# Minimum and maximum per routing tile: work moved between engines and a lookup in three bf16 parts, in a two-layer kernel

## The edit

The minima and maxima of tiles 0 to 11 are taken in three batches of four, on VectorE after slots 12, 13 and 15 (`tile_range`), and the masking that spreads them over 64 columns moves to GpSimd (`early_edges`). VectorE does tiles 12 and 13 and the reduction over the 14 tiles in the drain. In the drain tile 15's attention output goes ahead of the early extremes, tile 15's scale, shift and sign product (`affine`) and its mask go from GpSimd to VectorE. The lookup of minimum and maximum takes bf16 one-hots (`oh_cast` on ScalarE) and the values split into three bf16 parts, which are added as they are read from PSUM. The spline's rounding has fused steps. Placement is done by VectorE for tiles 0 to 9 and by 24 activations of ScalarE for tiles 10 to 15, and all additions to x are VectorE's.

```diff
-OUT_DVE, OUT_POOL = ((0, 4), (4, 8), (8, 10)), ((10, 13), (13, 16))
+OUT = ((0, 4), (4, 8), (8, 10), (10, 13), (13, 16))
+OUT_ACT = 10
...
+        ohTb = sb("ohTb", [NTILE, NT, P], BF16)
+        tmb = sb("tmb", [NTILE, 6], BF16)
+        tmr = sb("tmr", [NTILE, 2])
...
-            for i in range(3):
-                for name, pieces in (("out_dve", OUT_DVE), ("out_pool", OUT_POOL)):
-                    if i < len(pieces):
-                        n0, n1 = pieces[i]
-                        sp.wait_ge(sem[name], i + 1)
-                        sp.dma_start(ov[:, n0:n1, :], outb[:, n0:n1, :]).then_inc(sem["out_stored"], 16)
-            sp.wait_ge(sem["out_stored"], 5 * 16)
+            for i, (n0, n1) in enumerate(OUT):
+                sp.wait_ge(sem["out_dve"], i + 1)
+                sp.dma_start(ov[:, n0:n1, :], outb[:, n0:n1, :]).then_inc(sem["out_stored"], 16)
+            sp.wait_ge(sem["out_stored"], len(OUT) * 16)
...
+            def early_edges(q, part):
+
+                n0, n1 = 4 * q, 4 * q + 4
+                done = 2 * q + part
+                w = [P, 4, NTILE]
+                dst = (low, high)
+                if part == 0:
+                    pool.wait_ge(sem["tmm_ready"], q + 1)
+                    nc.gpsimd.tensor_scalar(bigm[:, n0:n1, :], oh[:, n0:n1, :], -BIG, BIG, ALU.mult, ALU.add)
+                    for i in range(2):
+                        last = nc.gpsimd.tensor_tensor(dst[i][:, n0:n1, :], oh[:, n0:n1, :],
+                                                       tmm[:, n0:n1, i:i + 1].to_broadcast(w), ALU.mult)
+                else:
+                    pool.wait_ge(sem["edge_steps"], done)
+                    for i in range(2):
+                        last = nc.gpsimd.tensor_tensor(dst[i][:, n0:n1, :], dst[i][:, n0:n1, :], bigm[:, n0:n1, :],
+                                                       (ALU.add, ALU.subtract)[i])
+                last.then_inc(sem["edge_steps"], 1)
+
             for s in range(NT):
                 slot(s)
-            for s in range(NT, NT + 4):
+                if s == 13:
+                    early_edges(0, 0)
+                if s == 14:
+                    early_edges(0, 1)
+                if s == 15:
+                    early_edges(1, 0)
+                    early_edges(1, 1)
+            for s in range(NT, NT + 3):
                 if live(s - 4):
                     route_mask(s - 4)
-                if live(s - 3):
+                if s - 3 < NT - 1:
                     scale5(s - 3)
                     shift5(s - 3)
                     signs(s - 3)
@@ -506,6 +532,10 @@
                 if live(s - 2):
                     rstd("ln4", ve4[:, 0:1], rs4[:, 0:1], s - 2)
                     rstd("ln5", ve4[:, 1:2], rs4[:, 1:2], s - 2)
+                if s == NT:
+                    early_edges(2, 0)
+                    early_edges(2, 1)
+            add4(NT - 1)
...
-            pool.wait_ge(sem["delta_ready"], 1)
-            for i, (n0, n1) in enumerate(OUT_POOL):
-                place(nc.gpsimd, n0, n1).then_inc(sem["place_pool"], 1)
-                pool.wait_ge(sem["place_pool"], i + 1)
-                nc.gpsimd.tensor_tensor(outb[:, n0:n1, :], outb[:, n0:n1, :],
-                                        xall[:, n0:n1, :], ALU.add).then_inc(sem["out_pool"], 1)
...
+            def oh_cast(g):
+                act.wait_ge(sem["ohT_ready"], g + 1)
+                nc.scalar.copy(ohTb[:, 4 * g:4 * g + 4, :], ohT[:, 4 * g:4 * g + 4, :]).then_inc(sem["ohTb_ready"], 1)
...
             slot(0, NT)
-            route_sign(14)
             for g in range(4):
                 look_out(g)
+            route_sign(14)
+            for g in range(3):
+                oh_cast(g)
             route_sign(15)
             oh_out(3)
+            oh_cast(3)
             look_out(4)
             look_out(5)
+            act.wait_ge(sem["delta_ready"], 1)
+            for n in range(OUT_ACT, NT):
+                for j in range(SLICE):
+                    last = nc.scalar.activation(outb[:, n, :].rearrange("p (t j) -> p j t", j=SLICE)[:, j, :], oh[:, n, :],
+                                                ACT.Copy, scale=delta[:, n, j:j + 1])
+                last.then_inc(sem["place_act"], 1)
...
+            pe.wait_ge(sem["ohTb_ready"], 4)
             pe.wait_ge(sem["mm_ready"], 1)
             for n in range(NT):
-                last = mm(bankA[:, 2 * n:2 * n + 2], ohT[:, n, :], table[:, ROW - 2:ROW], start=True, stop=True)
+                last = mm(bankA[:, 6 * n:6 * n + 6], ohTb[:, n, :], tmb[:, :], start=True, stop=True)
             last.then_inc(sem["mmt_psum"], 1)
...
+            def tile_range(n0, n1):
+                V.tensor_reduce(tmm[:, n0:n1, 0], xs[:, n0:n1, :], AX, ALU.min)
+                V.tensor_reduce(tmm[:, n0:n1, 1], xs[:, n0:n1, :], AX, ALU.max).then_inc(sem["tmm_ready"], 1)
+
+            def affine(t):
+                v.wait_ge(sem["xn5_ready"], t + 1)
+                v.wait_ge(sem["xf_ready"], t)
+                V.tensor_tensor(wk3[:, :], xn5, gam[:, :], ALU.mult).then_inc(sem["gamma_done"], 1)
+                v.wait_ge(sem["gamma_done"], t + 1)
+                v.wait_ge(sem["xf_masked"], t)
+                V.tensor_tensor(xf, wk3[:, :], bet[:, :], ALU.add).then_inc(sem["xf_ready"], 1)
+                v.wait_ge(sem["xf_ready"], t + 1)
+                V.tensor_tensor(wk1, xf, sig[:, :], ALU.mult).then_inc(sem["sgn_prod"], 1)
+
+            def route_mask(t):
+                v.wait_ge(sem["onehot_ready"], t + 1)
+                V.tensor_tensor(wk4[:, :].rearrange("p (n j) -> p n j", j=SLICE),
+                                xf.rearrange("p (n j) -> p n j", j=SLICE),
+                                oh[:, t, :].unsqueeze(2).to_broadcast([P, NTILE, SLICE]),
+                                ALU.mult).then_inc(sem["xf_masked"], 1)
...
             for s in range(NT):
                 slot(s, s)
+                if s in (12, 13, 15):
+                    n1 = min(4 * (s - 11), 12)
+                    v.wait_ge(sem["slice_ready"], n1)
+                    tile_range(n1 - 4, n1)
...
-            route_slice(13)
-            v.wait_ge(sem["slice_ready"], EARLY)
-            extremes(0, EARLY, (low[:, 0:EARLY, :], high[:, 0:EARLY, :]))
-            for i, (src, op) in enumerate(((low, ALU.min), (high, ALU.max))):
-                step(V.tensor_reduce(edge[:, i, 2, :], src[:, 0:EARLY, :].rearrange("p n t -> p t n"), AX, op))
             den_inverse(15, 0)
             den_inverse(15, 1)
             normalize(15)
-            route_tiles(14)
-            route_sums(14)
-            route_cluster(14)
+            route_slice(13)
             residual(15)
-            route_key(14)
             v.wait_ge(sem["x3_ready"], NT)
             norm_bn("ln4", 15)
+            norm_aggr("ln4", 15)
+            norm_var("ln4", 15)
+            v.wait_ge(sem["slice_ready"], EARLY)
+            extremes(EARLY - 2, EARLY, (low[:, EARLY - 2:EARLY, :], high[:, EARLY - 2:EARLY, :]))
+            ln4_apply(15)
+            route_tiles(14)
+            ln5_bn(15)
+            route_sums(14)
+            norm_aggr("ln5", 15)
+            route_cluster(14)
+            norm_var("ln5", 15)
+            route_key(14)
             route_best(14)
-            norm_aggr("ln4", 15)
             route_onehot(14)
-            norm_var("ln4", 15)
-            ln4_apply(15)
-            ln5_bn(15)
-            norm_aggr("ln5", 15)
-            norm_var("ln5", 15)
             ln5_apply(15)
+            affine(15)
+            v.wait_ge(sem["edge_steps"], 6)
+            for i, (src, op) in enumerate(((low, ALU.min), (high, ALU.max))):
+                step(V.tensor_reduce(edge[:, i, 2, :], src[:, 0:EARLY, :].rearrange("p n t -> p t n"), AX, op))
             route_slice(14)
             route_tiles(15)
             route_sums(15)
@@ -1687,6 +1752,7 @@
             route_key(15)
             route_best(15)
             route_onehot(15)
+            route_mask(15)
             route_slice(15)
...
-            V.tensor_reduce(table[:, ROW - 2:ROW - 1], bankC[0:NTILE, 0:P], AX, ALU.min)
-            V.tensor_reduce(table[:, ROW - 1:ROW], bankC[0:NTILE, P:2 * P], AX, ALU.max).then_inc(sem["mm_ready"], 1)
+            whole = table[:, ROW - 2:ROW]
+            step(V.tensor_reduce(whole[:, 0:1], bankC[0:NTILE, 0:P], AX, ALU.min))
+            step(V.tensor_reduce(whole[:, 1:2], bankC[0:NTILE, P:2 * P], AX, ALU.max))
+            settle()
+            step(V.tensor_copy(tmb[:, 0:2], whole))
+            settle()
+            step(V.tensor_tensor(tmr[:, :], whole, tmb[:, 0:2], ALU.subtract))
+            settle()
+            step(V.tensor_copy(tmb[:, 2:4], tmr[:, :]))
+            settle()
+            V.tensor_tensor(tmb[:, 4:6], tmr[:, :], tmb[:, 2:4], ALU.subtract).then_inc(sem["mm_ready"], 1)
             v.wait_ge(sem["mmt_psum"], 1)
-            step(V.tensor_copy(mmt[:, :, :].rearrange("p n a -> p (n a)"), bankA[:, 0:2 * NT]))
```

(28 more changed lines are left out.)

## What the kernel has to compute

```python
def layer1_ffn(x, gamma, beta, bases, slopes, output_scale):   # 2048 tokens of 256 channels
    xf = layernorm(x) * gamma + beta                # xf: (2048, 256)
    # signs of xf against the signs of the slopes give each token a cluster of 8
    # tiles and in it one tile of 64 (4 channels each): tile_idx
    ...
    x_slice = jnp.take_along_axis(xf, tok_dims, axis=1)      # the tile's 4 channels
    tok_min = x_slice.min(axis=1)
    tok_max = x_slice.max(axis=1)
    onehot = tile_idx[None, :] == jnp.arange(NUM_TILES)[:, None]
    tile_min = jnp.where(onehot, tok_min[None, :], jnp.inf).min(axis=1)   # over all tokens
    tile_max = jnp.where(onehot, tok_max[None, :], -jnp.inf).max(axis=1)
    mn = tile_min[tile_idx][:, None]
    mx = tile_max[tile_idx][:, None]
    u = jnp.clip((x_slice - mn) / (mx - mn + 1e-08), 0.0, 1.0 - 1e-06)
    gi = jnp.clip((u * GRID).astype(jnp.int32), 0, GRID - 1)
    b = spline_bases[tile_idx[:, None], j, gi]
    s = spline_slopes[tile_idx[:, None], j, gi]
    x_local = (u - gi.astype(u.dtype) / GRID) * GRID
    delta = (b + s * x_local) * output_scale[tile_idx][:, None]
    out = jnp.zeros_like(xf).at[jnp.arange(N)[:, None], tok_dims].set(delta)
    return x + out.reshape(B, S, D)
```

## The kernel as it stood

| | |
|---|---|
| Time, median of 3 runs | 603.88 us (601.68 to 605.89) |
| The profiled execution: its time, its span | 604.63 us, 602.7 us |
| Busy share PE / DVE / ACT / POOL | 80% / 77% / 50% / 38% |
| 543 to 571 us: busy PE, DVE, ACT, POOL | 7.96, 21.56, 4.21, 10.45 us |
| 571 to 579 us: busy PE, DVE | 7.14, 0.69 us |
| 588.4 to 600.2 us: busy DVE, POOL | 11.62, 10.24 us |
| Granted TensorE clock, 500 to 543, 543 to 571, after 571 us | 1.00, 0.58, 0.50 |
| One POOL TENSOR_TENSOR of 128x256; one small dependent DVE step of the spline, from start to start | 0.73 us; 0.20 to 0.26 us |
| DVE, start of tile 15's first reciprocal; end of its last instruction | 553.75 us; 600.12 us |
| Chain that ended last: PE / DVE / issue / ACT / POOL | 50% / 20% / 10% / 8% / 6% |

### Its profile

One profiled execution on the slowest core, in us unless ns is written; L12 is line 12 of the kernel. 1 busy time (PEld: TensorE's weight loads), 2 busy tenths in 40 slices (PEclk: granted clock), 3 DMA queues, 4 the chain that ended last, 5 costly groups with the idle time before them and its releaser, 6 DMA issues.

```text
span 602.7 us, 12126 instructions
## 1 busy us (share of the span) xinstructions
PE 483.9 (80%) x4490; PEld 298.9 (50%) x4490; DVE 461.4 (77%) x1030; ACT 302.4 (50%) x507; POOL 227.7 (38%) x333
## 2 busy tenths in 40 slices
PE   4778997999889765746999999999999998883340
PEld 3567684776767533413455544544454444442230
DVE  4468878767787764475679999999999999759558
ACT  1212443444453434415677877877877775661100
POOL 4000000000000013135556777777778863333326
PEclk9776988979999978755999999999999999996555
DMA  8921010100101002032333343333333422000004
GB/s 278 320 64 35 2 36 1 35 25 10 35 0 36 27 1 78 27 104 89 112 104 91 104 114 99 108 115 104 95 114 111 113 79 65 2 2 1 0 1 139
DMA packets 48225, 43.28 MB, mean 72 GB/s; under 512 B 4333, under 2 KB 44461, under 8 KB 48045
## 3 DMA queue, kind: packets, MB, share of 16 engines
q1 hardware_dynamic: 39213, 36.29, 20.2%
q10 hardware_dynamic: 8960, 6.29, 3.7%
HBM read 27.73 MB, written 14.68 MB: 70 GB/s over the span
## 4 chain that ended last, share of the span: by engine, by line
PE 50%; DVE 20%; issue 10%; ACT 8%; POOL 6%; DMA 5%; SPq 1%; POOLq 0%; DVEq 0%; ACTq 0%
PE bank L1024 12%; DVE lookf L1405 9%; PE big L889 8%; PE twin L856 3%; PE twin L845 3%; PE big L1007 3%; DMA scr<-parts 2%; PE twin L797 2%; DMA KS<-scr 2%; PE bank L947 2%; PE twin L804 2%; PE bank L956 2%; PE bank L814 2%; PE big L983 2%; PE twin L1007 1%
## 5 line engine op out<-in xcount | busy, mean ns | idle before, releaser
L384 POOL TENSOR_TENSOR rs<-ve,halfneg 128x1 f32<-128x1 f32 (+1 forms) x64 | 38.5, 601 | 272.0 <-DVE ve L1214 192.0
L1405 DVE TENSOR_REDUCE lookf<-big 128x4 bf16<-128x1024 f32 x85 | 102.3, 1216 | 21.5 <-PE big L983 20.9
L657 ACT ACTIVATE PB<-big 128x1024 f32<-128x1024 f32 x86 | 88.0, 1024 | 23.4 <-PE big L1007 22.1
L1024 PE MATMUL bank<-PB,VZ 128*32 128x256 f32 x1024 | 82.3, 389 | 2.0 <-ACT PB L657 2.0
L1024 PE MATMUL bank<-PB,OZ 128*32 128x256 f32 x1024 | 79.7, 379 | 0.0
L1405 DVE TENSOR_REDUCE lookf<-twin 128x4 bf16<-128x1024 f32 x43 | 52.3, 1216 | 6.9 <-PE twin L983 6.4
L889 PE MATMUL big<-PB,xhT 128*128 128x416 f32 x128 | 51.2, 546 | 0.0
L657 ACT ACTIVATE PB<-twin 128x1024 f32<-128x1024 f32 x42 | 43.1, 1025 | 12.9 <-PE twin L1007 12.1
L1024 PEld LDWEIGHTS bank<-PB,OZ 128*32 128x32 f32 x1024 | 35.3, 110 | 20.0
L585 ACT ACTIVATE outf<-big,aGh 128x832 f32<-128x832 f32 x16 | 15.2, 953 | 57.1 <-PE big L889 52.4
L397 POOL TENSOR_TENSOR wattn<-wattn,cos 128x256 f32<-128x256 f32 x32 | 23.5, 735 | 41.7 <-ACT wattn L622 41.2
(11 more groups left out here) (200 smaller groups left out, 1058.4 us busy)
## 6 DMA issues: line engine op xcount, KB each, us to landing
scr<-parts SPq DMA_DIRECT2D x32, 192.0 KB, 2.3
QS<-scr SPq DMA_DIRECT2D x32, 192.0 KB
KS<-scr SPq DMA_DIRECT2D x32, 192.0 KB
scr<-parts SPq DMA_DIRECT2D x32, 128.0 KB, 2.3
kT<-in_ctxT ACTq DMA_DIRECT2D x16, 128.0 KB, 2.4
vb<-in_ctx ACTq DMA_DIRECT2D x16, 128.0 KB, 2.7
PB<-in_slopes_row SPq DMA_DIRECT2D x1, 2048.0 KB, 9.3
cst<-in_ctx ACTq DMA_DIRECT2D x16, 128.0 KB, 2.7
```

The costliest lines, as they stand in the source:

```text
L384: nc.gpsimd.tensor_tensor(rs, ve, halfneg[:, 0:w], ALU.pow).then_inc(sem[name + "_rstd"], 1)
L657: nc.scalar.activation(PB[:, k, :], buf.rearrange("p s n -> p (s n)"), ACT.Exp, scale=float(HC) ** -0.5).then_inc(sem["exp_ready"], 1)
L1024: last = mm(AV[32 * g:32 * g + 32, den * D:(den + 1) * D], OZ[:, at:at + 32] if den else VZ[u][:, st * 4 + g, at:at + 32], PB[:, 4 * half ...
L1405: V.tensor_reduce(col, buf.rearrange("p a (i n) -> p a i n", i=2), AX, ALU.max).then_inc(sem["max_ready"], 1)
```

## Forecast, written ahead of the run

From about 543 us on, nothing was taken to overlap the last tile's chain of routing, lookup, spline and placement. Terms of -5.3, -3.8, -0.3, -3.1 and +0.4 summed to -12.1, so 591.8 us, between 587.5 and 596.5.

## Timing with the edit

The edit saved 2.6% of the run time.

The changed kernel takes 587.55 us (median of four runs, 584.27 to 589.85) beside 604.78 us for the kernel before (median of four, 601.68 to 605.89; the 603.88 us on record before were the median of three of them). The ratio is 0.9739, with a 95% interval of 0.9699 to 0.9778: faster. The profiled execution took 589.85 us, with a span of 588.0 us.

What follows compares the result with a forecast made beforehand.

Steps and rivals of the forecast that it cites:

- the drain: After tile 15's attention output: spreading leaves VectorE and the 3.21 us reduction goes behind tile 15's affine, -5.3 us.
- the lookup of minimum and maximum: On TensorE after the drain: 16 bf16 passes of some 2.1 us replace 32 float32 passes of 7.0 us, -3.8 us net.
- the placement: Last stage: VectorE without GpSimd beside it takes 8.3 us in place of 11.7, -3.1 us with the final stores.
- the spline's rounding: Between lookup and placement: fused spline steps give -0.3 us.
- GpSimd's last batch: In the drain: some 4 us on GpSimd, delaying the reciprocal root that tile 15 needs.
- The splitting steps: In the lookup: four dependent VectorE steps of 0.24 us each; with a wider PSUM read they give 1.1 us back.
- the stores: At the kernel's end: the final stores may queue behind one another, counted within the placement's -3.1 us.
- The 0.4 us set aside for the batches in slots 13 to 15: Before the drain: the batches fall into GpSimd's gaps but may slow VectorE, +0.4 us.

## Looking back

### Why the prediction came out as it did

The kernel became faster because four stretches behind the last tile's attention became shorter, in a chain beside which little else runs. They are the drain (6.0 us of the 14.7 between the two spans), the lookup of minimum and maximum (5.5), the placement (3.8, of which the last store gives 0.75 back) and the spline's rounding (0.3). The prediction named these and had the direction; it said 591.8 us, and 587.55 were measured, inside the range of 587.5 to 596.5 by 0.05 us. Its four runs spread over 5.6 us, so that the number fell inside is luck; the direction and three of the four terms are not.

The drain was forecast at -5.3 us and gave -5.97. The argument was that tile 15 no longer waits for the early extremes, that their last reduction still stands before its sign sums, and that GpSimd's last batch delays its reciprocal square root. It held: tile 15's chain now starts as soon as its attention output is copied, the 3.21 us reduction stays in front of its sign sums, and GpSimd's last batch delays its root. With the new order alone and the spreading still on VectorE, the drain took 25.36 us, against 27.79 before and 21.82 with everything. So the order, with tile 15's scale, shift, sign product and mask moved to VectorE, gave 2.4 us and the move of the spreading to GpSimd 3.5. The forecast had nothing for one part of this: of the 2.4 us, 1.4 are large VectorE steps that ran faster once GpSimd did not work beside them, 4.25 us in place of 5.61. The batch was priced at 4 us by the 0.73 us of other GpSimd instructions of that size and took 3.04 us.

The lookup of each token's minimum and maximum is the mis-sized term: -3.8 us forecast, -5.55 measured. The step that failed was "Sixteen bf16 passes, with a load of 94 ns at a higher clock, should take some 2.1 us". They took 0.56 us. The 94 ns was the duration of one load's row, and a duration is not a spacing: loads and matmuls of consecutive passes overlap, and the starts were 27 ns apart. With three times as many passes the wait grew by 0.85 us, which is 27 ns for each of the 32. The float32 passes before were (6.98 - 0.35) / 31 = 214 ns apart at the same granted clock of 0.50, so the clock has no part in the difference between the two. With the lookup alone put back to float32 the passes took 6.98 us again and that stretch grew by 5.56 us; the whole kernel took 593.39 us. The splitting steps were forecast right, 0.96 us against 0.77; the wider read of the result added 0.07.

A page bears on this. In the Trainium skill, "TensorE: Matmul & The Clock Gate", section "Weight-path perf modes — Fast Weight Load (FWL) and DoubleRow", states that loads of 128 columns that aren't float32 use a faster path. The trace agrees in part: 27 ns between bf16 loads of 128 columns and 214 between float32 passes, but bf16 loads of 64 columns came 28 ns apart as well, so the full width did not decide it here. No run tells the load's share of the 214 ns from that of the float32 multiplication. By the same page's "LDWEIGHTS (loading the stationary operand)", a load of 128 columns takes, as an estimate by the page's formula, about 128 / 1.2 = 107 ns. That is near the 101 ns of the row, but it is not what sixteen of them cost one after another.

The spline was forecast at -0.3 and gave -0.29: two dependent steps fewer gave 0.36 us, and the wider read, which stands in this stage of the table, took 0.07.

The placement was forecast at -3.1 us with the stores and gave -3.02. The argument was that VectorE is slowed by GpSimd beside it, that ScalarE can place six tiles in time, and that the stores may queue. All of it is shown: with the placement back on both engines the addition of 128x1024 took 2.38 us again in place of 1.23, and the stretch 11.72 us in place of 7.95. With all 16 tiles on VectorE alone it took 9.94 us, and ScalarE's taking six of them gave the rest: its 24 activations took 5.89 us, and no addition waited for them. GpSimd's help with six tiles had cost more than doing them. The stores do queue: 3.33 us from the last addition to the end, in place of 2.58, with the DMA engines busy without a gap from 583 to 587 us.

The 0.4 us set aside for the batches in slots 13 to 15 can be neither confirmed nor denied: the drain's start moved by 0.13 us between the two traces, but from run to run it moves by far more. With no such batch it came at 542.69 us, in the middle of the others.

The terms add up to -12.1 us forecast and -14.7 between the two traces. The medians are 17.2 us apart; the remaining 2.5 us are scatter that no term explains. The profiled execution of the changed kernel was the slowest of its four, and in eight profiled executions of kernels whose code up to there is the same but for the small batches, the copy of tile 15's attention output started anywhere between 539.29 and 543.54 us. The granted TensorE clock differs there in part: from 20 to 40 us it was 0.57 in the two traces compared here and 0.66 in the other six, and from 300 us to the drain 1.00 in all. How much of the scatter that explains is open.

### What to carry to other kernels

At the end of a kernel, where one chain runs alone, price every stage of it and look for work in it that doesn't depend on the last tile: part of it can go to an idle engine, and the rest behind a step whose result another engine needs first. Here the first gave 3.5 us and the second, with what moved along, 2.4. Take what a run of many small matmuls costs from the distance between their starts in a group, not from the mean duration of one. Before a second engine is given half of an elementwise stage, check how long the first takes beside it: here VectorE alone did 16 tiles in 9.9 us and VectorE with GpSimd in 11.7.

### What the runs showed of the hardware

- Bf16 passes with 2 or 6 moving columns start 27 ns apart at a granted clock of 0.50, the 1.2 GHz level, whether the load has 128 or 64 columns. Float32 passes of 2 columns start 214 ns apart at that clock. So for this lookup the type of the operands set the price of a pass.
- Four small VectorE steps that each wait for the one before cost 0.77 us on 64x2 elements, 0.19 us a step, and beside a read of the result that was wider by 0.07 us that is all that three-part splitting added on VectorE.
- Small ScalarE activations of 128x64 with a scale from SBUF run at 5.89 / 24 = 0.245 us each, and 24 of them beside VectorE's additions left these at 1.23 us: ScalarE did not slow VectorE.
- With GpSimd at work beside it, VectorE's addition of 128x1024 with two inputs took 2.38 us in place of 1.23, and GpSimd's product of 128x256 took 1.46 us beside VectorE's spreading in place of 0.72.
- On GpSimd, one piece of the spreading took 0.61 to 0.91 us for 128x256, and 0.41 us where it had a single input.
